# Last feed-forward stage moved into the block of the second attention, with shared buffers, and its last row normalisation on VectorE

**Trace summary.** One profiled execution on the slowest core, in us unless ns is written; L12 is line 12 of the kernel. 1 busy time (PEld: TensorE's weight loads), 2 busy tenths in 40 slices (PEclk: granted clock), 3 DMA queues, 4 the chain that ended last, 5 costly groups with the idle time before them and its releaser, 6 DMA issues. The chain is left out here.

```text
span 2552.5 us, 68349 instructions
## 1 busy us (share of the span) xinstructions
PE 2029.0 (79%) x26748; PEld 1180.0 (46%) x26748; DVE 1951.9 (76%) x5296; ACT 1552.8 (61%) x2872; POOL 1276.3 (50%) x1115
## 2 busy tenths in 40 slices
PE   5999999999999996311167828899898988988698
PEld 3777777777777776300033312233233322322354
DVE  4777787778777775787746717899999989997586
ACT  4666666666666662000033417788888888887598
POOL 5777777666777771005475267533433343331122
PEclk9999999999999997555588958999999999999799
DMA  4333333333333330001132232321122112210001
GB/s 120 82 84 83 82 81 85 77 77 85 85 77 89 81 81 8 0 0 39 49 96 79 69 68 60 51 41 27 26 34 40 30 26 32 39 33 2 14 27 36
DMA packets 105797, 140.13 MB, mean 55 GB/s; under 512 B 24949, under 2 KB 80149, under 8 KB 105238
## 3 DMA queue, kind: packets, MB, share of 16 engines
q1 hardware_dynamic: 99350, 123.37, 22.0%
q0 software_dynamic: 6144, 12.60, 1.7%
HBM read 26.55 MB, written 16.78 MB: 17 GB/s over the span
## 5 line engine op out<-in xcount | busy, mean ns | idle before, releaser
L1841 DVE TENSOR_REDUCE d_nmax_<-d_s_ 128x2 bf16<-128x1024 f32 x512 | 612.7, 1220 | 75.1 <-PE d_s_ L2003 72.4
L1752 ACT ACTIVATE d_pT_<-d_t_ 128x512 f32<-128x512 f32 x1024 | 558.3, 602 | 118.8 <-PE d_t_ L2015 105.9
L281 POOL TENSOR_TENSOR a_other<-a_other,a_rope 128x512 f32<-128x512 f32 x256 | 325.3, 1292 | 261.3 <-DMA a_other<-a_raw 261.0
L2028 PE MATMUL d_o_<-d_pT_,d_v_ 128*32 128x256 f32 x4096 | 316.9, 393 | 0.2 <-ACT d_pT_ L1752 0.2
L349 ACT ACTIVATE a_pT<-a_t 64x384 f32<-64x384 f32 x512 | 248.1, 485 | 18.8 <-PE a_t L604 7.7
L2015 PE MATMUL d_t_<-d_qs_,d_ks_ 49*128 49x512 bf16 x1024 | 202.2, 390 | 53.7 <-ACT d_pT_ L1752 49.9
L312 ACT COPY a_v<-a_proj 128x512 f32<-128x512 f32 x128 | 74.9, 586 | 238.2 <-PE a_proj L514 238.2
L2003 PE MATMUL d_s_<-d_ks_,d_qs_ 48*128 48x512 bf16 x1024 | 200.8, 387 | 14.8 <-DVE d_nmax_ L1841 9.5
L1208 ACT ACTIVATE c_hT_<-c_in_,c_beta_,c_gamma_ 128x512 f32<-128x512 f32 x16 | 12.4, 777 | 281.6 <-PE c_in_ L1329 281.6
L2015 PEld LDWEIGHTS d_t_<-d_qs_,d_ks_ 49*128 49x128 bf16 x1024 | 50.9, 93 | 279.6 <-ACT d_pT_ L1752 202.4
L2028 PEld LDWEIGHTS d_o_<-d_pT_,d_v_ 128*32 128x32 f32 x4096 | 87.8, 108 | 181.2 <-ACT d_pT_ L1752 121.2
(11 more groups left out here) (267 smaller groups left out, 4827.0 us busy)
## 6 DMA issues: line engine op xcount, KB each, us to landing
a_other<-a_raw SPq DMA_DIRECT2D x512, 128.0 KB, 2.3
d_qs_<-d_part_ SPq DMA_DIRECT2D x192, 64.0 KB
d_ks_<-d_part_ SPq DMA_DIRECT2D x192, 64.0 KB
a_xpre<-x SPq DMA_DIRECT2D x16, 256.0 KB, 3.8
a_xres<-x SPq DMA_DIRECT2D x16, 256.0 KB, 3.8
c_xs_<-sorted_x SPq DMA_DIRECT2D x16, 256.0 KB, 2.7
c_w_<-e_w SPq DMA_DIRECT2D x16, 256.0 KB
sorted_x<-c_xs_ SPq DMA_DIRECT2D x16, 256.0 KB, 2.0
```

What stands on the lines that cost most here:

```text
L281: nc.gpsimd.tensor_tensor(other[s % 2][:, side, :], other[s % 2][:, side, :], rope[:, 1, :], ALU.mult).then_inc(rope2_done, 1)
L1752: nc.scalar.activation(pT[kt][pair][:, a, :], t_bank(j, turn)[:], ACT.Exp).then_inc(t_read, 1)
L1841: nc.vector.reduce_max(out, s_bank(unit, e)[:], AX_X, negate=True).then_inc(s_read, 1)
L2028: ins = nc.tensor.matmul(o_ps[HC * i:HC * (i + 1), cols], v[e.k][:, kt, g * GH + i, :], pT[kt][i // 2][:, i % 2, cols], start=(kt, half) = ...
```

**Starting point.**

| | us |
|---|---|
| median of 3 runs | 2562.07 |
| lowest, highest | 2557.89, 2569.11 |
| the profiled execution | 2554.34 |
| its span | 2552.5 |
| busy PE / VectorE / ScalarE / GpSimd | 2029.0 / 1951.9 / 1552.8 / 1276.3 |

**Reference program.**

```python
x = x + _layernorm(_L1_attn_ref(_layernorm(x), Wqkv, bqkv, Wout, bout))
x = x + _layernorm(_L1_ffn_ref(_layernorm(x), W1, b1, phases, w_real, w_imag, W2, b2))

def _L1_ffn_ref(x, W1, b1, theta, w_real, w_imag, W2, b2):      # W1: 128 x 512
    hidden = x @ W1 + b1
    imag = w_imag * sin(theta + hidden * 0.1)
    quantum_phase = cos(theta) * w_real + sin(theta) * w_imag
    return relu(hidden + quantum_phase * imag * 0.1) @ W2 + b2
```

**Modification.**

`l1_ffn` no longer opens a block. It declares its own small tensors, its weights and two `near` buffers (four before), takes the large buffers and all PSUM banks from the attention, and returns one program for each engine. The attention's block runs them: SyncE issues the seven loads right after the attention's own (the identity is shared); VectorE computes the angles at step 40 and the factors at step 52 of the last batch; the rest of each engine's program follows that engine's last attention step. The normalised rows move from ScalarE to VectorE, subtract and multiply instead of scale and bias, so GpSimd's product for the bias and VectorE's negated mean are gone. VectorE's normalised input moves from the second to the third column group. GpSimd's last `sums(NCH - 2)` comes ahead of its last `scaling`.

```diff
+Programs = namedtuple("Programs", "loads sync gpsimd scalar vector tensor")
+Lent = namedtuple("Lent", "ident zz zT gT frac sn pre yn xo in_ps h_ps y_ps")
 # l1_attention
+        lent = Lent(ident=ident, zz=(zz, plus), zT=(zT, attT),
+                    gT=[[pT[2 * k + f // 2][0][:, f % 2, :] for f in range(4)] for k in range(2)],
+                    frac=[pT[0][1][:, k, :] for k in range(2)], sn=[pT[1][1][:, k, :] for k in range(2)],
+                    pre=[pT[2][1][:, k, :] for k in range(2)],
+                    yn=[pT[3][1][:, k, :].rearrange("p (t c) -> p t c", t=NT) for k in range(2)], xo=(quot, att),
+                    in_ps=o_ps, h_ps=[s_ps[f // 2][:, f % 2, :] for f in range(4)], y_ps=t_ps[0:2])
+        last = l1_ffn(nc, ctx, x, mean, rstd, x_done, mean3_ready, rstd3_ready, lent, *ffn_weights, out)
+        COLUMNS_FROM, FACTORS_FROM = STEPS * (NB - 1) + 40, STEPS * (NB - 1) + 52
 # sync
                 sp.dma_start(ks[k][SHIFT:SHIFT + 65:64, :, :], ones[:]).then_inc(stack_set, 16)
+            last.loads(sp)
...
             turns(sp, step)
+            last.sync(sp)
 # gpsimd
+            last_constants, last_rest = last.gpsimd(pool)
+            last_constants()
             turns(pool, step)
             pool.wait_ge(rstd3_ready, NB)
+            last_rest()
 # scalar
             turns(act, step)
+            last.scalar(act)
 # vector
                 own_steps(turn, n)
+                if isinstance(turn.n, int) and STEPS * turn.n + n == COLUMNS_FROM:
+                    last_angles()
+                if isinstance(turn.n, int) and STEPS * turn.n + n == FACTORS_FROM:
+                    last_factors()
...
             turns(dve, step)
+            last_rest()
 # tensor
             turns(pe, step)
+            last.tensor(pe)
 # l1_ffn, vector
+        def normalised(c, k):
+            if isinstance(c, int) and c <= U:
+                dve.wait_ge(mean_done, c + 1 if c < U else NCH)
+                dve.wait_ge(rstd_ready, c + 1 if c < U else NCH)
...
+        def angles_of_columns():
+            normalised(0, 0)
+            dve.wait_ge(loaded, 16 * NLOADS)
...
+        def factors_of_columns():
+            dve.wait_ge(sines, 1)
...
+            normalised(1, 1)
+        def rows(c, k):
+            dve.wait_ge(rstd2_ready, c + 1)
+            if not (isinstance(c, int) and c < U):
+                dve.wait_ge(x_ready, c - 1)
+            for t in range(NT):
+                ins = nc.vector.tensor_scalar(yn[k][:, t, :], y_ps[k][:, t * C:(t + 1) * C], mv2[:, t, 0:1],
+                                              rstd2[k][:, t:t + 1], ALU.subtract, ALU.mult)
+            ins.then_inc(yn_ready, 1)
+        def one(c, turn, k, before, left):
+            for f in range(NF):
+                fraction(c, f)
+                if f >= 1:
+                    combine(c, f - 1)
+                elif before >= 1:
+                    combine(c - 1, NF - 1)
+                if f == 1 and before >= 2:
+                    rows(c - 2, k)
+                if f == 2 and left > U:
+                    normalised(c + U, k)
+                if f == NF - 1 and before >= 1:
+                    statistics(c - 1, 1 - k)
+        def rest():
+            chunks(dve, one)
+            combine(NCH - 1, NF - 1)
+            rows(NCH - 2, 0)
+            statistics(NCH - 1, 1)
+            rows(NCH - 1, 1)
 # l1_ffn, scalar, gpsimd
-            def rows(c, k):
-                act.wait_ge(rstd2_step, 2 * c + 2)
...
-                for t in range(NT):
-                    ins = nc.scalar.activation(yn[k][:, t, :], y_ps[k][:, t * C:(t + 1) * C], ACT.Identity,
-                                               bias=shift2[k][:, t:t + 1], scale=rstd2[k][:, t:t + 1])
-                ins.then_inc(yn_ready, 1)
-                pool.wait_ge(rstd2_step, 2 * c + 1)
-                nc.gpsimd.tensor_tensor(shift2[k][:], nm2[:], rstd2[k][:], ALU.mult).then_inc(rstd2_step, 1)
```

More of the change, by code:

```diff
@@ L1374, in _, with l1_ffn, sb, sem @@
             turn_back(U * TURNS - 1, U - 1)
-def l1_attention(nc, x, pos, sorted_rows, mean, rstd, wqk_d, wv_d, bqk_d, bv_d, wo_d, bo_d, rope_d, ident_in):
+Programs = namedtuple("Programs", "loads sync gpsimd scalar vector tensor")
+Lent = namedtuple("Lent", "ident zz zT gT frac sn pre yn xo in_ps h_ps y_ps")
+def l1_ffn(nc, ctx, x, mean, rstd, x_done, mean_done, rstd_ready, lent, w1_d, b1_d, phase_d, real_d, imag_d, w2_d, b2_d,
+           out):
+    _, TILES, C = x.shape
+    NT = 4
+    CH = NT * 128
+    NCH = TILES // NT
+    F = w1_d.shape[1]
+    NF = F // 128
+    U = 2
+    TURNS = NCH // U
+    INV = 1.0 / (2 * np.pi)
+    MAGIC = 1.5 * 2.0 ** 23
+    P1 = 6.28125
+    P2 = float(np.float32(int((2 * np.pi - P1) * 2 ** 21) / 2 ** 21))
+    P3 = float(np.float32(2 * np.pi - P1 - P2))
+    TURN = 6.283185
+    LAG_Y = 3
+    out_v = out.rearrange("(n t p) c -> n p t c", p=128, t=NT)
+    def sb(name, shape, dt=F32):
+        return ctx.enter_context(nc.sbuf_tensor("e_" + name + "_", shape, dt))
+    def sem(name):
+        return ctx.enter_context(nc.semaphore("e_" + name))
+    w1 = sb("w1", [128, F])
+    w2 = sb("w2", [128, NF, C])
+    b1 = sb("b1", [128, NF])
+    b2 = sb("b2", [1, NT, C])
+    one_row = sb("one_row", [1, 128])
+    phase = sb("phase", [128, NF])
+    real = sb("real", [128, NF])
+    imag = sb("imag", [128, NF])
+    ident = lent.ident
+    kk = sb("kk", [128, NF])
+    red = [sb(f"red{k}", [128, NF]) for k in range(2)]
+    theta = sb("theta", [128, NF])
+    quarter = sb("quarter", [128, NF])
+    whole = sb("whole", [128, NF])
+    cosine = sb("cosine", [128, NF])
+    sine = sb("sine", [128, NF])
+    qa = sb("qa", [128, NF])
+    qb = sb("qb", [128, NF])
+    gain = sb("gain", [128, NF])
+    offset = sb("offset", [128, NF])
+    zz, zT = lent.zz, lent.zT
+    offset_angle = sb("offset_angle", [128, NF])
+    near = [sb(f"near{k}", [128, CH], I32) for k in range(2)]
+    frac, sn, pre, gT, yn, xo = lent.frac, lent.sn, lent.pre, lent.gT, lent.yn, lent.xo
+    st2 = sb("st2", [128, NT, 6])
+    mv2 = sb("mv2", [128, NT, 2])
+    ve2 = sb("ve2", [128, NT])
+    rstd2 = [sb(f"rstd2{k}", [128, NT]) for k in range(U)]
+    neg_half = sb("neg_half", [128, NT])
+    in_ps, h_ps, y_ps = lent.in_ps, lent.h_ps, lent.y_ps
+    loaded = sem("loaded")
+    const_set = sem("const_set")
+    chain = sem("chain")
+    angles = sem("angles")
+    sines = sem("sines")
+    factors = sem("factors")
+    zz_ready = sem("zz_ready")
+    turned = sem("turned")
+    zT_ready = sem("zT_ready")
+    h_done = sem("h_done")
+    near_ready = sem("near_ready")
+    frac_ready = sem("frac_ready")
+    sin_ready = sem("sin_ready")
+    pre_ready = sem("pre_ready")
+    relu_done = sem("relu_done")
+    y_done = sem("y_done")
+    stat_step = sem("stat_step")
+    var2_ready = sem("var2_ready")
+    rstd2_ready = sem("rstd2_ready")
+    yn_ready = sem("yn_ready")
+    x_ready = sem("x_ready")
+    stored = [sem(f"stored{k}") for k in range(U)]
+    NLOADS = 7
+    def chunks(engine, one):
+        for c in range(2 * U):
+            one(c, c // U, c % U, c, NCH - c)
+        with engine.Fori(2, TURNS - 1) as i:
+            for u in range(U):
+                one(U * i + u, i, u, NCH, NCH)
+        for u in range(U):
+            one(NCH - U + u, TURNS - 1, u, NCH, U - u)
+    def loads(sp):
+        for dst, src in ((w1, w1_d), (phase, phase_d), (b1, b1_d), (real, real_d), (imag, imag_d),
+                         (b2, b2_d), (w2, w2_d.rearrange("(f p) c -> p f c", p=128))):
+            sp.dma_start(dst[:], src).then_inc(loaded, 16)
+    def sync(sp):
+        with sp.Fori(0, TURNS) as i:
+            for u in range(U):
+                c = U * i + u
+                sp.wait_ge(x_ready, c + 1)
+                sp.dma_start(out_v[c], xo[u][:]).then_inc(stored[u], 16)
+        for u in range(U):
+            sp.wait_ge(stored[u], 16 * TURNS)
+    def gpsimd(pool):
+        def constants():
+            nc.gpsimd.memset(neg_half[:], -0.5).then_inc(const_set, 1)
+            nc.gpsimd.memset(one_row[:], 1.0).then_inc(const_set, 1)
+            pool.wait_ge(const_set, 2)
+        def scaling(c, k):
+            pool.wait_ge(var2_ready, c + 1)
+            if not (isinstance(c, int) and c < U):
+                pool.wait_ge(yn_ready, c - 1)
+            nc.gpsimd.tensor_tensor(rstd2[k][:], ve2[:], neg_half[:], ALU.pow).then_inc(rstd2_ready, 1)
+        def sums(c, k, stores):
+            if stores is not None:
+                pool.wait_ge(stored[k], 16 * stores)
+            pool.wait_ge(yn_ready, c + 1)
+            nc.gpsimd.tensor_tensor(xo[k][:], yn[k][:], x[:, bass.ds(NT * c, NT), :], ALU.add).then_inc(x_ready, 1)
+        def one(c, turn, k, before, left):
+            if before >= 1:
+                scaling(c - 1, 1 - k)
+            if before >= 2:
+                sums(c - 2, k, turn - 1 if before >= 2 * U else None)
+        def rest():
+            pool.wait_ge(x_done, NCH)
+            chunks(pool, one)
```

(182 more changed lines are left out.)

296 lines of the change are left out of this document (removed).

**Estimate beforehand.** ScalarE was taken to bound the steady blocks before, at 9.18 of 9.49 us, with VectorE the gate at the boundary after. Savings of 18 + 1 + 4 + 0.6, about 24 us, gave 2538 us, range 2528 to 2548.

**Outcome.** Faster: a run takes 0.73% less time than it did.

| | before | after |
|---|---|---|
| median, 5 runs each | 2562.07 us | 2547.04 us |
| lowest, highest | 2557.89, 2577.64 | 2538.28, 2549.95 |
| ratio, 95% interval | | 0.9927 [0.9898, 0.9956] |
| profiled execution, its span | 2554.34, 2552.5 | 2538.28, 2536.4 |
| VectorE / ScalarE busy | 1951.9 / 1552.8 | 1975.2 / 1532.1 |

What follows compares the result with a forecast made beforehand.

Steps and rivals of the forecast that it cites:

- the forecast of 18 us for the boundary: Between attention and last stage: first fraction near 2373.8 instead of 2391.92, as it follows VectorE's last mean; saves 18 us.
- The step on what is given back: Attention's end: factors and second normalisation ahead of output rows, about 2.2 us against GpSimd's power of 1.02; adds 1.2 us.
- a gap of VectorE: Attention's end: VectorE's eleven small angle steps and first normalisation lie in a gap after the attention's last quotients.
- The step "about 1 us more because the first four hidden products are ready": Start of the last stage: the first four hidden products are ready by the first fraction; saves about 1 us.
- The steady part: Per 512-token block: ScalarE about 7.8 us, VectorE about 8.85, PE up to 9.11; 9.2 us expected, 4 us saved over 14.
- the 340 of a normalisation from SBUF: Steady part: VectorE's four new row operations priced by its 340 ns normalisation, adding 1.1 us as they overlap.
- The tail: End of the kernel: loses a GpSimd step and has shorter rows; saves 0.6 us.
- The rival, VectorE as the bound at 10.8 us per chunk: Steady part: VectorE's new rows and waits for two engines eat 20 us; 2560 us, no change; chance within 0.5%: 0.07.

**Why the prediction held in its range, and where its terms were off.**

The main cause is the boundary between the second attention and the last stage. Before the change 19.57 us passed between VectorE's last mean of the attention and its first fraction of the last stage; in one block it is 0.08 us. With the normalised rows put back on ScalarE and everything else of the change kept, the kernel still had a ratio of 0.9949 [0.9927, 0.9971] to before, against 0.9927 [0.9898, 0.9956] for the whole change, and the stretch from the attention's last quotients to the end was 14.9 us shorter than before, of 20.2 for the whole change. The two intervals overlap, so that split rests on the stretches of single profiles.

The gap had three parts in series, and the forecast of 18 us for the boundary (19 saved, 1.2 given back) fits: 19.49 saved and 1.37 given back, 18.1. Moving only the loads out of it, in two blocks, left 15.06 us, so waiting for the weights was 4.5 us. Of these 15.06 us, 6.9 passed before VectorE was released from the end of the attention's block, 5.27 of them in GpSimd's drain; this part is read from the timeline and was not tried by itself. The rest was set-up in series, the column work with the first normalised inputs, transposes and hidden product: doing it after the attention's last step in the merged kernel brought 7.0 us of gap back. That the loads are early is not itself needed: issued 28 to 32 us before the last mean they gave the same gap of 0.07 us.

The step on what is given back forecast 1.2 us, all for the column factors and the second normalised input ahead of the attention's output rows. These cost 0.87 us. The other 0.51 us lies ahead of GpSimd's addition of the output bias. The angles and the first normalised input were said to lie in a gap of VectorE; they do, but they delay a variance, and behind it another power on GpSimd, which ends only as the addition starts, 6.19 us after the quotients (5.68 before). The output projection ran at the higher clock in the changed kernel, which brought nothing, as the power came last. It took 1.13 us there, and 2.05 with the rows back on ScalarE:

```profile
2365.86 1.13 PE L2372 MATMUL d_t_<-d_wo_,d_attT_ 128*128 128x128 f32 x8 [0.77 <-ACT d_attT_ L2146]
```

```profile
2367.00 2.05 PE L2376 MATMUL d_t_<-d_wo_,d_attT_ 128*128 128x128 f32 x8 [0.77 <-ACT d_attT_ L2150]
```

From the quotients to the last mean the two kernels took 14.95 and 14.99 us. At the lower clock the projection is about as late as the power: with the column work behind the attention's last step, and the projection at 2.05 us again, the addition still started 6.14 us after the quotients. So how much of the 0.51 us the angles cost depends on the clock, and that 1.37 in all came so near to 1.2 is in part luck.

The step "about 1 us more because the first four hidden products are ready" missed as a sum: the way from the first fraction to the bias product of chunk 3 (the matmul that starts the fourth chunk's second product) became 0.44 us longer. The products were ready, and the first second product started 3.28 us after the first fraction instead of 4.11, 0.83 sooner. But TensorE had nothing to do until then, and the prediction put nothing on that. (The 0.44 itself is within what profiles differ by: with two blocks as before that way took 30.77, 31.17 and 31.39 us.) The windows of the kernel after in that wait and behind it, with the granted clock third from the end:

```profile
2377.40:2381.16 3.76, 0.00 (x0) 0.00 (x0) 3.53 (x11) 2.57 (x5) 1.02 (x1) 0.93 0.00 0
2381.16:2384.38 3.22, 3.22 (x10) 2.47 (x11) 2.47 (x7) 2.23 (x4) 0.00 (x0) 0.56 0.00 0
```

And the first second products behind the wait, beside the same group a little later:

```profile
2381.16 2.08 PE L1713 MATMUL d_t_<-e_w_,d_pT_ 128*128 128x128 f32 x8 [3.78 <-ACT d_pT_ L1555]
...
2386.54 1.16 PE L1713 MATMUL d_t_<-e_w_,d_pT_ 128*128 128x128 f32 x8 [0.24 <-ACT d_pT_ L1555]
```

TensorE issued nothing from 2377.40 to 2381.16, and in the next 3.22 us the granted clock was 0.56, mostly the lower of its two levels (1.2 of 2.4 GHz): eight matmuls took 2.08 instead of 1.16 us and the two of the next hidden product (from 2383.03) 1.51 instead of 1.02, which adds 1.4 us. From the first second product to the bias product of the second chunk it took 9.52 us, where the kernel before took 8.25. The merged kernel with the column work behind the attention's last step keeps TensorE busy up to its first second product (4.75 of the 4.84 us ahead of it), and the same eight matmuls take 1.16 us:

```profile
2388.84 1.16 PE L1713 MATMUL d_t_<-e_w_,d_pT_ 128*128 128x128 f32 x8
```

There that way took 8.24 us, and in the two other merged kernels, with an idle stretch of 3.4 us, 9.63 and 9.66. The Trainium skill, "TensorE: Matmul & The Clock Gate", Part 1, says that a gate sets the clock by how busy the array has been; the trace agrees, with 0.56 behind the idle stretch.

The steady part was forecast at 9.2 us per chunk and 4 us in all, and came at 9.205 and 3.69 over the twelve from chunk 3. Of these 3.69, 0.67 is the last of the twelve alone, which took 8.82 instead of 9.49. ScalarE was forecast at 7.8 us and had 7.91, though four operations of 455 ns off 9.18 would be 7.36: they overlap. One size in it was off: the rows on VectorE take 404 ns each from PSUM, not the 340 of a normalisation from SBUF, 1.37 us for four and not 1.1. The Trainium skill, "VectorE: DVE Perf Modes", section on the TRN2 errata, gives 120 cycles of fixed cost for a PSUM source and 58 for one in SBUF, at 0.96 GHz, from which 65 ns more is the estimate, if the rate per element is the same from both; the trace agrees with 64. The same row adds the elements divided by a rate: at two elements per cycle from SBUF and one from PSUM the estimate would be 131 ns, and the trace would not agree; no run here shows the rate. The size did not count, as VectorE did not become the bound. The chain of waits over a chunk of the kernel after (start us, us, what) shows what did:

```profile
2460.18 1.16 PE d_t_ L1713 x8
...
2464.39 1.05 PE d_t_ L1710 x2
...
2466.53 0.88 PE d_s_ L1703 x2
...
2467.43 0.05 ACT e_near_ L1543
...
2468.01 0.71 ACT d_pT_ L1548
2468.72 0.62 ACT d_pT_ L1555
...
2469.39 0.71 PE d_t_ L1713 x4
```

The chain runs on TensorE from 2460.18 to 2467.4. Then ScalarE, which has waited for a hidden product to make its `near` (2467.43), makes in its fixed order the sine and the relu of earlier products, and the next second product on TensorE (2469.39) waits for that relu. VectorE has no part in these 2 us. The kernel before shows the same limit, in the starts of its bias product:

```profile
2404.28 1.12 PE L2407 MATMUL e_y_<-e_b_,e_one_row_ 1*128 1x512 f32 x2
```

```profile
2413.48 1.12 PE L2407 MATMUL e_y_<-e_b_,e_one_row_ 1*128 1x512 f32 x2
...
2422.69 1.12 PE L2407 MATMUL e_y_<-e_b_,e_one_row_ 1*128 1x512 f32 x2
...
2432.07 1.12 PE L2407 MATMUL e_y_<-e_b_,e_one_row_ 1*128 1x512 f32 x2
...
2441.56 0.69 PE L2407 MATMUL e_y_<-e_b_,e_one_row_ 1*128 1x512 f32 x1
```

From the second chunk's product to the fourth's it ran at 9.20 and 9.21 us. ScalarE's rows join in the third chunk (2411.09), and behind the fourth chunk's product the distance went to 9.38 and 9.49 (2422.69 to 2432.07 to 2441.56). So taking the rows off ScalarE could give 0.28 us per steady chunk and no more, wherever they went, as long as the rest of the order stays.

The tail was forecast 0.6 us shorter and came 1.19 us longer. Up to the last residual sum it is 1.51 shorter: 0.48 behind the last group of second products, which is what was forecast, and 1.03 ahead of it, which was not. With the rows back on ScalarE that stretch took 11.94 us, as before (11.93), so both come from the rows. But the term left out that a merged block has a merged exit. GpSimd's drain costs about 81 ns for each indirect transfer that the block issued: in the kernel before, one gather added to the last block made its final drain 1452 ns instead of 1371, and 32 made it 3984. The attention's 64 gathers make 5.2 us, though the last of them was issued at 1620.5 in the kernel before, 750 us ahead of the exit. Before, this stood in the boundary, and it counts in the 19.49 us saved there. After, it stands at the end, partly under the last store, and 2.70 us of it show. The change removed less of it than the boundary alone suggests.

From the last quotients on about 24 us were forecast and 20.2 measured. The two missed terms are 1.44 us (1 us forecast as saved, 0.44 lost, with the lower clock behind the idle stretch) and 1.79 us (the tail). In the whole span the profiles show 16.1, as the stages ahead of the attention, the same in both kernels, took 5.30 us longer in that execution. Over the eight profiles of this study they took 1463.5 to 1481.9 us. So the rest of the distance between 2538 forecast and the median of 2547.04 is no larger than what these stages alone do, and the interval of the ratio leaves 11 to 26 us open for the change. The median lies 1 us inside the range's upper end, so that it lies inside at all is in part luck.

The rival, VectorE as the bound at 10.8 us per chunk, did not come about: it was busy about 8.8 of 9.2 us and lay off the chain of waits. The 10.8 was not worked out from any row.

**What to carry to other kernels.**

Price a boundary between two blocks by the way from the last useful instruction to the first one that the steady pipeline needs, and cut it into drain, loads and serial set-up work: here they were 6.9, 4.5 and 8.1 of 19.6 us, so none alone was half of it, and each had to be hidden. When blocks are merged, the exit cost of the one moves to the end of the other; look for the engine that drains longest. Before work is moved off the busiest engine, look for a stretch where that work is absent, such as the first chunks of a pipeline: the period there is what the move can reach.

**What the runs showed of the hardware.**

- GpSimd's drain at a block's exit grew by 81 to 82 ns for each indirect transfer issued in the block, though the transfers had long landed: 1 gather added 81 ns and 32 added 2613 ns to a drain of 1371, of which 1.26 us is a sum still running. In the kernel before, the attention's block with 64 drained for 5271 ns, an earlier one with 64 for 5.25 us after GpSimd's last work, and a block without any for 41 ns.
- One idle stretch of 3.76 us on TensorE, which looked like free waiting, cost 1.4 us afterwards in matmuls at the lower clock (eight in 2.08 us); without such a stretch the same eight took 1.16 us.
- Untouched stages of 1463.5 to 1481.9 us from one execution to the next dwarf a change of 4 us. Part of it is seen in the first 12 us of the span: the same four normalisations of the first input took VectorE 1.98 us in two of the eight profiles and 5.21 us in six. What makes them slow was not tried.
